# Two additions of a state-space loop move from VectorE to GpSimd

**Profiler page.** How to read it: one execution, slowest core, us unless ns; L and a number is a source line. 1 busy time by engine, 2 the same in 40 slices (tenths; PEclk the granted TensorE clock), 3 DMA queues, 4 the chain that set the end, 5 groups by cost and what they waited for, 6 DMA issues and landing times. The chain is left out here.

```text
span 1505.7 us, 20863 instructions
## 1 busy us (share of the span) xinstructions
PE 1411.9 (94%) x8112; PEld 1053.6 (70%) x8112; DVE 709.4 (47%) x1470; ACT 384.7 (26%) x812; POOL 264.2 (18%) x379
## 2 busy tenths in 40 slices
PE   8899999997687999999989989999999999999998
PEld 4456666676676767777766768577877868778776
DVE  0245544549988877778777335611112112121124
ACT  1111222255555444444432210001111111111110
POOL 2011111214243141314234003220000000000003
PEclk9999999998799999999999999999999999999999
DMA  9732227400100122221233239555668577576635
GB/s 368 269 138 113 113 112 294 141 1 1 43 8 8 36 71 64 70 64 50 72 118 91 85 138 359 214 204 207 245 240 290 208 278 276 208 292 238 248 129 161
DMA packets 129888, 235.73 MB, mean 157 GB/s; under 512 B 8203, under 2 KB 40971, under 8 KB 125206
## 3 DMA queue, kind: packets, MB, share of 16 engines
q1 hardware_dynamic: 121846, 214.21, 39.8%
q0 software_dynamic: 4864, 15.21, 2.9%
q10 hardware_dynamic: 3104, 5.31, 0.9%
HBM read 217.34 MB, written 18.94 MB: 157 GB/s over the span
## 5 line engine op out<-in xcount | busy, mean ns | idle before, releaser
L2320 PEld LDWEIGHTS psC<-C_hTs,C_w 128*128 128x128 f32 x1536 | 209.3, 190 | 6.7 <-issue 6.7
L2320 PE MATMUL psC<-C_hTs,C_w 128*128 128x160 f32 x1536 | 212.1, 300 | 0.0
L2526 DVE TENSOR_TENSOR C_hTs<-C_sl,psC 128x160 f32<-128x160 f32 x128 | 41.1, 321 | 209.9 <-ACT C_sl L2396 209.9
L2328 PE MATMUL psC<-C_w,C_hTs 128*128 128x512 f32 x256 | 114.1, 598 | 0.9 <-DVE C_hTs L2526 0.8
L1098 PE MATMUL psAB<-arena,w_in_a 128*128 128x128 f32 x768 | 107.5, 276 | 7.0 <-ACT arena L1378 7.0
L2396 ACT ACTIVATE C_sl<-psC 128x160 f32<-128x160 f32 x128 | 38.9, 304 | 266.0 <-PE psC L2320 193.9
L1098 PEld LDWEIGHTS psAB<-arena,w_in_a 128*128 128x128 f32 x768 | 96.4, 192 | 10.5 <-ACT arena L1463 8.3
L2249 POOL DMA_INDIRECT C_gathered<-expert_rows,C_slot_i x16 | 16.7, 1046 | 478.7 <-DMA expert_rows<-C_gathered 474.2
L341 PEld LDWEIGHTS psAB<-arena 128*128 128x128 f32 x768 | 88.1, 192 | 14.0 <-issue 7.1
L341 PE MATMUL psAB<-arena 128*128 128x128 f32 x768 | 92.6, 278 | 2.1 <-ACT arena L522 1.4
L2328 PEld LDWEIGHTS psC<-C_w,C_hTs 128*128 128x128 f32 x256 | 47.3, 190 | 55.6 <-issue 54.6
(11 more groups left out here) (283 smaller groups left out, 2329.9 us busy)
## 6 DMA issues: line engine op xcount, KB each, us to landing
C_w<-in_ew SPq DMA_DIRECT2D x48, 1024.0 KB, 9.5
C_w<-in_ew SPq DMA_DIRECT2D x16, 2048.0 KB, 10.9
arena<-in_sw SPq DMA_DIRECT2D x96, 256.0 KB, 3.3
arena<-in_ctxT SPq DMA_DIRECT2D x16, 1024.0 KB, 6.9
arena<-in_ctx SPq DMA_DIRECT2D x16, 1024.0 KB, 6.9
w_in_a<-in_ew SPq DMA_DIRECT2D x16, 1024.0 KB, 7.3
C_w<-in_sw SPq DMA_DIRECT2D x8, 1024.0 KB, 16.2
C_w<-in_sw SPq DMA_DIRECT2D x3, 2048.0 KB, 13.0
```

What stands on the lines that cost most here:

```text
L2320: mm = nc.tensor.matmul(ps[:, 2 + m % 3, a * CAP:(a + 1) * CAP], w_of(q, a, k, m), xsT[q][:, k, :], start=(k == 0), stop=(k == KD - 1))
L2328: mm = nc.tensor.matmul(ps[:, 5 + q, :], eT[q][:, m, 0:P], w2[q][:, m, :], start=(m == 0), stop=(m == MH - 1))
L2526: nc.vector.tensor_tensor(eT[q][:, m, :], sl[m % 2][:, 0:CAP], ps[:, 2 + m % 3, CAP:2 * CAP], ALU.mult).then_inc(s_e, 1)
```

**Timings so far.**

| | before |
|---|---|
| median of 3 executions | 1507.48 us (1505.62 to 1508.11) |
| profiled execution, its own time | 1507.38 us |
| its span in the trace | 1505.7 us |
| TensorE matmul busy | 1411.9 us (94%) |
| VectorE busy | 709.4 us (47%) |
| ScalarE busy | 384.7 us (26%) |
| GpSimd busy | 264.2 us (18%) |

**Task.**

```python
xz = x @ W_in
xe, z = jnp.split(xz, 2, axis=-1)
xc = silu(conv(xe))                            # four taps over time
proj = xc @ W_xproj                            # time step, B and C
dt = jax.nn.softplus(dt_raw @ W_dt + b_dt)     # (rows, 1024)
...
state = state * dec_t[..., None] + (dt_t * x_t)[..., None] * B_t[:, None, None, :]
y_t = jnp.einsum('bhdn,bn->bhd', state, C_t)
...
y = (y + xh * D_skip) * silu(z)
y = (y - mu) * jax.lax.rsqrt(var + LN_EPS) * ln_g + ln_b
return y @ W_out
```

**Modification.** GpSimd's list gets two operations. `positive_part_added(t)` adds `pos` into `dts`, 128 x 1024; for tile 0 it runs before the loop, and for tile t+1 in step t behind the last products of tile t. `offset_added(t)` adds `b_out` into tile t of `xres`, 128 x 512; it runs behind the spread of B over the chunks, in the last step behind the last products. Both count up one new semaphore. VectorE drops its two additions and waits for that semaphore before it subtracts from `dts` and before it adds the block's output to `xres`. Two semaphores of the group sums become one, which leaves the order of the work as it was.

```diff
+        def positive_part_added(t):
+            pool.wait_ge(s_pos, t + 1)
+            pool.wait_ge(s_ln, t + 1)
+            nc.gpsimd.tensor_tensor(dts[:], pos[:], dts[:], ALU.add).then_inc(s_pool_sum, 1)
+
+        def offset_added(t):
+            pool.wait_ge(s_bo, 1)
+            pool.wait_ge(s_xm, t + 1)
+            nc.gpsimd.tensor_tensor(xres[:, t, :], xres[:, t, :], b_out[:], ALU.add).then_inc(s_pool_sum, 1)
...
             if t > 0:
                 last_products(t, q)
             if more:
+                positive_part_added(t + 1)
                 pairs(t + 1)
 
                 pool.wait_ge(s_u_mm, 4 * t + 4)
                 b_by_chunk(t + 1)
+                offset_added(t)
                 chunk_products(t + 1, 1 - q, range(FIRST_PAIRS))
+            else:
+                offset_added(t)
             rsqrt(1, t)
             rsqrt(2, t)
...
             dve.wait_ge(s_pos, t + 1)
             dve.wait_ge(s_ln, t + 1)
-            front(t, nc.vector.scalar_tensor_tensor(t0[:], t1[:], 1.0, t0[:], ALU.subtract, ALU.subtract),
-                  nc.vector.tensor_tensor(dts[:], pos[:], dts[:], ALU.add))
+            front(t, nc.vector.scalar_tensor_tensor(t0[:], t1[:], 1.0, t0[:], ALU.subtract, ALU.subtract))
+            dve.wait_ge(s_pool_sum, max(2 * t, 1))
             front(t, nc.vector.tensor_tensor(dts[:], dts[:], t0[:], ALU.subtract))
...
-        def offset_added(t):
-            done["back"] = 0
-            back(t, nc.vector.tensor_tensor(xres[:, t, :], xres[:, t, :], b_out[:], ALU.add))
-
...
             dve.wait_ge(s_out, t + 1)
+            dve.wait_ge(s_pool_sum, min(2 * t + 3, 2 * NT))
             back(t, nc.vector.scalar_tensor_tensor(xres[:, t, :], ps[:, B_OUT, :], rstd[1][:], xres[:, t, :],
                                                    ALU.mult, ALU.add))
...
-            offset_added(t)
+            done["back"] = 0
...
             A.rsqrt(2, Z)
+            B.positive_part_added(0)
             B.b_by_chunk(0)
```

More of the change, by code:

```diff
@@ L881, in state_space @@
     s_ln = sem("B_ln")
+    s_pool_sum = sem("B_pool_sum")
     s_cb = sem("B_cb")
@@ L909, in state_space @@
     s_y = sem("B_y")
-    s_ysum = sem("B_ysum")
     s_mean = sem("B_mean")
@@ L913, in state_space @@
     s_sq = sem("B_sq")
-    s_sqsum = sem("B_sqsum")
+    s_sum = sem("B_group_sum")
     s_vcol = sem("B_vcol")
@@ L1066, in step @@
                 b_by_chunk(t + 1)
+                offset_added(t)
                 chunk_products(t + 1, 1 - q, range(FIRST_PAIRS))
+            else:
+                offset_added(t)
             rsqrt(1, t)
             rsqrt(2, t)
-        return pieces(cleared=cleared, rsqrt=rsqrt, pairs=pairs, b_by_chunk=b_by_chunk, first_products=first_products,
+        return pieces(cleared=cleared, rsqrt=rsqrt, positive_part_added=positive_part_added, pairs=pairs, b_by_chunk=b_by_chunk, first_products=first_products,
                       last_products=last_products, step=step)
@@ L1239, in mean @@
             if t in SUMMED:
-                pe.wait_ge(s_ysum, 2 * SUMMED.index(t) + 2)
+                pe.wait_ge(s_sum, 4 * SUMMED.index(t) + 2)
                 of = ysum
@@ L1259, in output @@
             if t in SUMMED:
-                pe.wait_ge(s_sqsum, 2 * SUMMED.index(t) + 2)
+                pe.wait_ge(s_sum, 4 * SUMMED.index(t) + 4)
                 of = sqsum
@@ L1525, in scalar @@
                       pair_weights=pair_weights, decays=decays, offset_in=offset_in, gains=gains, step=step)
-    OWN_F, OWN_C, OWN_B = 2 * MC + 3, 2 * Q - 1 + MC, 2 * (Q - 2) + 3
+    OWN_F, OWN_C, OWN_B = 2 * MC + 2, 2 * Q - 1 + MC, 2 * (Q - 2) + 2
     def vector(dve):
@@ L1684, in gated, with groups_summed @@
                 dve.wait_ge(s_y, t + 1)
-                groups_summed(t, st[:, 0:4, 0:P], y[q], s_ysum)
-        def groups_summed(t, room, of, s_sum):
-            n = 2 * SUMMED.index(t)
+                groups_summed(4 * SUMMED.index(t), st[:, 0:4, 0:P], y[q])
+        def groups_summed(n, room, of):
             nc.vector.tensor_tensor(room, of[:, 0:4, :], of[:, 4:8, :], ALU.add).then_inc(s_sum, 1)
@@ L1695, in squares_summed @@
                 dve.wait_ge(s_sq, t + 1)
-                groups_summed(t, st[:, 4:8, 0:P], sq, s_sqsum)
+                groups_summed(4 * SUMMED.index(t) + 2, st[:, 4:8, 0:P], sq)
         def centred(t, q):
```

**Effect.** The kernel now needs 0.82% more time.

The changed kernel takes 1519.95 us (median of four executions, 1518.95 to 1520.32) against 1507.8 us before on the same chip. The ratio is 1.0082 with a 95% interval of 1.0067 to 1.0098: slower by 0.8%. The span of the profiled execution grew from 1505.7 to 1518.6 us.

A forecast was written before the change was run, and what follows sets the result against it. TensorE is busy 94% of the span, but VectorE is the slower engine in the first two steps. Gains of 1.0, 1.6, 1.17 and 0.3 us make 4.1, off 1507.48: 1503.4 us, range 1500.6 to 1506.4.

The forecast's parts named there:

- The step that failed: In the loop's second step the sum is ready in time, but postponed pair products slow VectorE somewhat; gain 1.6 us.
- Step 0 and the sum before the loop: VectorE waits about 1 us of 2 saved in the first step, gaining 1.0; before the loop it also waits, gaining 0.3.
- The third step: In the loop's third step, the gain is no more than TensorE's 1.17 us wait for VectorE.
- The clock: At the means, TensorE's shorter idle times may keep its clock up; more gain possible, no size given.
- the estimate of 2.5: GpSimd's sum of 1,024 columns takes 2.5 us, about 3 us beside a busy VectorE.
- Later steps: After the loop's third step, the change gains nothing.
- The rival that was named: Before the loop and in the first step, GpSimd's 5 us sum delays VectorE: about 1510 us; slower by over 0.2%: 0.06.

**Why the prediction was wrong.**

**The main cause.** GpSimd's sum of the positive part stops VectorE. In step 1 the sum takes 2.40 us, the longest of VectorE's skip operations, which add `xh * D_skip`, grows to 2.44 us, and the eight of them from 2.98 to 6.28 us. Behind them stands the normalise, which makes the tile for TensorE's next input transposes; TensorE then waits 3.03 us for it, at the head of steps 1 and 2 alike. Of the 12.9 us that steps 0 to 2 lose in the profiled pair, 8.1 us are this later start of the input transposes. One more sum on GpSimd that nobody uses, put into the kernel before, makes it slower by 0.74% (1518.17 us); the change makes it slower by 0.82%. With two fills of the same buffer in that sum's place, as long but reading nothing, the skip takes 2.28 us. These fills cost 0.43% (1513.6 us) all the same, in the profiled execution through a stopped normalise in step 0 and a lower clock in the output matmuls of steps 0 and 1.

**The step that failed** is that of step 1, the loop's second, where the prediction said that the sum would be ready in time and that GpSimd's work would slow VectorE only somewhat, for a gain of 1.6 us. The sum was ready in time, but VectorE paid for it with its own standstill; the step lost 7.1 us. The prediction had priced GpSimd's slowness beside VectorE (four products in 3.21 us), and VectorE's beside GpSimd only with the 0.3 us or so by which 1.6 falls short of the additions saved. The trace before had a larger price to show: the skip operations took 2.98 us in step 1 beside GpSimd's products and 2.19 us alone, ahead of step 0 (VectorE, before):

```profile
374.66 2.19 DVE L1656 SCALAR_TENSOR_TENSOR arena<-arena 128x128 f32<-128x128 f32 x8
```

**What the slack was worth.** The prediction counted VectorE late only where TensorE already waited for it, at the mean ahead of the layer norm and once in the third step. It did not ask how close TensorE stood behind the normalise at the head of the step: there TensorE came to its transposes with no wait, but the normalise had ended only 0.26 us ahead in step 1. The saved additions lie behind the normalise, and after the change VectorE waited 2.59 us for ScalarE further on in step 1. So the loss counted and the gain did not.

**Step 0 and the sum before the loop.** The prediction expected VectorE to wait for GpSimd's result and still to gain 1.0 and 0.3 us. In place of a wait, the normalise stretched from 0.59 to 2.48 us in step 0, and a scale of the attention block from 0.93 to 2.82 us ahead of the loop. The first cost 1.9 us. The head of step 0 came 0.6 us later; that the second caused it is not shown, since it came 0.7 us later with the fills too, which put nothing on GpSimd ahead of the loop.

**The third step** was to give back the 1.17 us that TensorE waited there for VectorE. It lost 3.8, of which 3.03 us are the new wait for the normalise.

**The clock** was hoped to stay up at the means, if TensorE stood less. TensorE did stand less at the mean of step 1, 1.41 instead of 5.58 us, but from the mean to the output matmuls the granted clock was 0.66 of 2.4 GHz instead of 0.77. Behind the new wait of 3.03 us for the normalise the projection of step 1 ran at 0.70. In the five kernels in which TensorE came to these transposes without a wait, the one before among them, that projection ran at 1.00, and in the two in which it waited 2.02 us, at 0.83. The output matmuls of step 1 took 8.67 instead of 6.97 us at a granted 0.80, and for that no cause is shown.

**What held.** GpSimd's sum took 2.34 us in step 0 and 2.40 us in steps 1 and 2, near the estimate of 2.5 and under the 3 us beside a busy VectorE. VectorE did not wait for it in these steps. Later steps give and cost nothing: with both additions on GpSimd from step 3 on alone, the kernel took 1506.93 us (ratio 1.0007), though the skip is stopped there too, for 5.09 us.

**The rival that was named** had the right side and mostly the wrong form: GpSimd's sum taking 5 us, VectorE waiting for it with its own operations stretched too, and 1510 us. The sum was not slowed and VectorE did not wait for it; only the stretched operations came, and the kernel took 1519.95 us.

**The offset** by itself costs little (1509.43 us with it alone on GpSimd, ratio 1.0016). Behind the sum it does harm: in steps 1 and 2 it stops another of the stretched skip operations, 6.28 us instead of 5.28 with the positive part alone on GpSimd (1514.21 us). That is 1.0 us in each of the two steps. Of the other 3.7 us between the two kernels' times, 2.9 us in the profiled executions are the lower clock at the output matmuls of step 1 and just ahead of them, whose cause is open.

The Trainium skill has a rule for this in "SBUF — State Buffer", section "Who interferes with whom": a VectorE instruction with two SBUF inputs contends with a GpSimd instruction that reads SBUF, not with one that only writes, and whichever comes second is blocked in full. The traces agree: the skip operations of step 1 took 5.28 us with the sum and 2.28 with the fill. The same section of the Trainium skill counts `tensor_scalar` among the operations that can, when their operands meet certain conditions, enter a mode that takes both ports and then contend with GpSimd. The trace fits this: the normalise, a `tensor_scalar`, took 1.92 us beside the fill in step 0 and 0.59 before. Which mode it ran in, no run here shows.

**What stays open.** The slow clock at the output of step 1 and just ahead of it (2.9 us in the changed kernel) also shows with the offset alone on GpSimd, with the fills, and where GpSimd's sum was made to wait for the normalise (1514.39 us). It does not show in the kernel before, with the positive part alone, with the unused sum, and with both additions moved only from step 3 on. It follows none of the causes tested, and single executions of the kernel before lie between 1503.35 and 1510.04 us. So up to 3 of the 12.9 us in the profiled pair may be such a matter of the execution; no run here decides it.

**What to carry to other kernels.**

An addition moved from VectorE to GpSimd was not gone from VectorE here, where GpSimd's sum read SBUF beside two-input operations (2.98 to 5.28 us for the skip with the sum alone): look at what VectorE runs in the stretch in which GpSimd would work, and count GpSimd's duration there as VectorE's. The price is paid only where another engine follows closely: in step 1 the normalise was 0.26 us ahead of TensorE, in step 3 2.16 us, and from step 3 on the same standstill cost nothing. That is where such work can go. A long operation in a trace can be a wait in disguise, so compare durations by line, not waits alone.

**What the hardware showed that was not expected.**

VectorE stands until GpSimd's operation is done; it is not merely slowed: 2.44 us for a skip operation of 0.37 us beside a sum of 2.40 us. The stopped normalise of step 0 ends 0.29 us behind the recorded end of GpSimd's operation both times, beside the sum (386.71 against 386.42) and beside the fill (386.26 against 385.97). It also goes the other way: GpSimd's four pair products took 3.93 us in step 0 beside VectorE's two-input operations of 1,024 columns, and 1.78 us in step 1 beside skip operations of 128 columns. A fill of 2,048 columns (1.80 us), which reads nothing, left the two-input skip operations alone in step 1 and stopped a `tensor_scalar` with one input tensor in step 0.
